# Eight-core chain of attention and MLP blocks: first-pair order, weight queue, early table loads, chunked row maximum and idle matmuls before norm transposes

## The diff under test

- SyncE's queue in L0 attention: the first pair's pieces of wk, wv, wq are issued between the chunks of the context, each with a semaphore of its own; the rest of these weights, Wo and the mask inputs come behind the first pair's `kx` copies. The MLP weights are issued behind the second pair's copies, in L0 and L3.
- The second pair's q and the first chunk of its k are made between the first pair's `rate` steps instead of behind them.
- In L0 the first chunk of the context is split ahead of the norm's second tile.
- `touch`, an activation on one column per partition into a tile that nobody reads, names the next function (Sqrt, Exp, Gelu, Silu, Sigmoid) where ScalarE has just used the last one. The Tanh of the gates moves from the start to behind the second values copy.
- The memory stage takes its row maximum over four chunks as they are scored, with a small reduction behind, instead of one pass over 1601 columns.
- Matmuls of the identity into PSUM that nobody reads stand in front of the norm's transposes: 6 of 128 columns in memory and in cross; in self 3 of 256 columns stand in front and 2 behind, where 4 stood behind.

```diff
+def touch(act, st, function):
+
+    act.activation(st.scratch[:, :], st.zero[:, :], function)
+
+
 def load_first(sp, st, io):
...
     sp.dma_start(st.ident[:, :], io["ident"]).then_inc(st.ident_loaded, 16)
-    sp.dma_start(st.gates[:, 0, :], io["gates"].to_broadcast([P, 4])).then_inc(st.gates_loaded, 16)
...
-def load_qkv_ahead(sp, st, io, n):
+def qkv_pieces(st, io, n):
...
     to_k, to_v = flat[:, 8 * D:12 * D], flat[:, 12 * D:16 * D]
-    first, others = st.qkv_first[n], st.qkv_loaded[n]
-    sp.dma_start(to_k[:, 0:P], wk[:, 0:P]).then_inc(first, 16)
-    sp.dma_start(to_v[:, 0:2 * P], wv[:, 0:2 * P]).then_inc(first, 16)
-    sp.dma_start(to_q[:, :, 0:P], wq[:, :, 0:P]).then_inc(first, 16)
-    return [(to_k[:, P:], wk[:, P:], others), (to_v[:, 2 * P:], wv[:, 2 * P:], others), (to_q[:, :, P:], wq[:, :, P:], others)]
-
-
-def load_qkv_rest(sp, rest):
-    for to, source, loaded in rest:
+    loaded, others = st.qkv_first[n], st.qkv_loaded[n]
+    first = [(to_k[:, 0:P], wk[:, 0:P], loaded["k"]), (to_v[:, 0:2 * P], wv[:, 0:2 * P], loaded["v"]),
+             (to_q[:, :, 0:P], wq[:, :, 0:P], loaded["q"])]
+    rest = [(to_k[:, P:], wk[:, P:], others), (to_v[:, 2 * P:], wv[:, 2 * P:], others), (to_q[:, :, P:], wq[:, :, P:], others)]
+    return first, rest
+
+
+def load_all(sp, pieces):
+    for to, source, loaded in pieces:
         sp.dma_start(to, source).then_inc(loaded, 16)
...
                 pe.wait_ge(g_copied, b + 2)
-                pe.wait_ge(maxed, 2 * b + qt + 1)
-                for c, w in SCORE_CHUNKS:
-                    ins = pe.matmul(ps_s[:, c:c + w], g_sb[par][:, qt * P:(qt + 1) * P], ctxT[par][:, c:c + w],
-                                    start=True, stop=True)
-                ins.then_inc(scored, 1)
+                for i, (c, w) in enumerate(SCORE_CHUNKS):
+                    n = len(SCORE_CHUNKS) * (2 * b + qt) + i
+                    if n >= len(SCORE_CHUNKS):
+                        pe.wait_ge(chunk_maxed, n - len(SCORE_CHUNKS) + 1)
+                    pe.matmul(ps_s[:, c:c + w], g_sb[par][:, qt * P:(qt + 1) * P], ctxT[par][:, c:c + w],
+                              start=True, stop=True).then_inc(scored, 1)
...
             def first():
+                keep_busy(pe, st, ps_gu, 6)
                 norm.tensor(pe)
...
             def rowmax(b, qt):
-                dve.wait_ge(scored, 2 * b + qt + 1)
                 dve.wait_ge(turned, NG * (2 * b + qt + 1))
                 dve.sem_inc(dve_passed, 1)
-                dve.tensor_tensor_reduce(out=probs[qt][:, :], in0=ps_s[:, 0:S], in1=zeros[:, :], scale=-1.0, scalar=BIG,
-                                         op0=ALU.add, op1=ALU.min, accum_out=negmax[:, qt:qt + 1]).then_inc(maxed, 1)
+                for i, (c, w) in enumerate(SCORE_CHUNKS):
+                    n = len(SCORE_CHUNKS) * (2 * b + qt) + i
+                    dve.wait_ge(scored, n + 1)
+                    dve.tensor_tensor_reduce(out=probs[qt][:, c:c + w], in0=ps_s[:, c:c + w], in1=zeros[:, c:c + w], scale=-1.0,
+                                             scalar=BIG, op0=ALU.add, op1=ALU.min, accum_out=parts[:, qt, i:i + 1])\
+                        .then_inc(chunk_maxed, 1)
+                dve.wait_ge(chunk_maxed, len(SCORE_CHUNKS) * (2 * b + qt + 1))
+                dve.tensor_reduce(negmax[:, qt:qt + 1], parts[:, qt, :], AX_X, ALU.min).then_inc(maxed, 1)
...
                 copy_u(B - 1)
+                touch(act, st, ACT.Sigmoid)
...
             if first:
+                ctxT = io["ctxT"].rearrange("a c s -> (a c) s")
                 load_first(sp, st, io)
+                pieces, rest = qkv_pieces(st, io, n)
                 for chunk, (c, w) in enumerate(EVEN_CHUNKS):
-                    sp.dma_start(st.ctxT[:, c:c + w], io["ctxT"].rearrange("a c s -> (a c) s")[:, c:c + w])\
-                        .then_inc(st.ctx_loaded[chunk], 16)
-                rest = load_qkv_ahead(sp, st, io, n)
-            if first:
+                    sp.dma_start(st.ctxT[:, c:c + w], ctxT[:, c:c + w]).then_inc(st.ctx_loaded[chunk], 16)
+                    load_all(sp, pieces[chunk - 1:chunk] if chunk else [])
+                sp.dma_start(mask_row_in, io["mask_row"].to_broadcast([P, S_EVEN // 4])).then_inc(masks_loaded, 16)
                 sp.dma_start(mask_in[:, :], io["mask"]).then_inc(masks_loaded, 16)
-                sp.dma_start(mask_row_in, io["mask_row"].to_broadcast([P, S_EVEN // 4])).then_inc(masks_loaded, 16)
-                masks.load(sp)
-                load_qkv_rest(sp, rest)
-                load_wo_ahead(sp, st, io, n)
-            load_mlp_ahead(sp, st, io, n)
+                sp.dma_start(st.gates[:, 0, :], io["gates"].to_broadcast([P, 4])).then_inc(st.gates_loaded, 16)
             for j in range(NJ):
...
                                      ko[j % 2][h][own(h), c:c + w].bitcast(F32)).then_inc(k_repeated[chunk], 16)
+                if first and j == 0:
+                    load_all(sp, rest)
+                    load_wo_ahead(sp, st, io, n)
+                    masks.load(sp)
+                if j == 1:
+                    load_mlp_ahead(sp, st, io, n)
...
                         make_v(0, FIRST_V_AT[chunk, h])
+                    if (chunk, h) == (2, 0):
+                        make_q(1)
+                    if (chunk, h) == (3, 1):
+                        make_k(1, 0)
             pe.wait_ge(consts_ready, 2 * HG)
...
                 more = j < NJ - 1
-                if more:
+                if j and more:
                     make_q(j + 1)
...
                         pv(j, tile)
-                    if more and k in K_AT:
+                    if more and k in K_AT and (j or k):
                         make_k(j + 1, K_AT[k])
...
             if first:
-                act.wait_ge(st.gates_loaded, 16)
-                act.activation(st.gates[:, 1, :], st.gates[:, 0, :], ACT.Tanh).then_inc(st.gates_ready, 1)
+                act.wait_ge(st.zero_ready, 1)
+                touch(act, st, ACT.Sqrt)
             def ctx_high(i):
...
             norm.root(act)
+            if first:
+                ctx_high(0)
             norm.first_tile(act)
...
             if first:
-                for i in range(CHUNKS):
+                for i in range(1, CHUNKS):
                     ctx_high(i)
...
             copy_k(0, 3)
-            for part in range(1, V_PARTS):
+            take_v(0, 1)
+            if first:
+                act.wait_ge(st.gates_loaded, 16)
+                act.activation(st.gates[:, 1, :], st.gates[:, 0, :], ACT.Tanh).then_inc(st.gates_ready, 1)
+            touch(act, st, ACT.Exp)
+            for part in range(2, V_PARTS):
                 take_v(0, part)
+            copy_q(1)
+            copy_k(1, 0)
             place_tops(0)
...
                 more = j < NJ - 1
-                if more:
+                if j and more:
                     copy_q(j + 1)
...
                         take_u(j - 1)
-                    if more and k in COPY_K_AT:
+                    if more and k in COPY_K_AT and (j or k):
                         copy_k(j + 1, COPY_K_AT[k])
...
                         place_tops(j + 1)
+            touch(act, st, ACT.Sqrt)
             take_u(NJ - 1)
...
+            if first:
+                dve.memset(st.zero[:, :], 0.0).then_inc(st.zero_ready, 1)
             norm.rows_ready(dve)
-            norm.second_tile(dve)
-            dve.wait_ge(x_hi_ready, 1)
-            dve.tensor_tensor(x_lo[:, :, :], st.XT[:, :, :], x_hi[:, :, :].bitcast(F32), ALU.subtract).then_inc(x_ready, 1)
             if first:
...
                     .then_inc(ctx_ready[0], 1)
+            norm.second_tile(dve)
+            dve.wait_ge(x_hi_ready, 1)
+            dve.tensor_tensor(x_lo[:, :, :], st.XT[:, :, :], x_hi[:, :, :].bitcast(F32), ALU.subtract).then_inc(x_ready, 1)
             split_k(0, 0)
...
+            keep_busy(pe, st, ps_st[0], 6)
             norm.tensor(pe)
...
                 take_v(g)
+            touch(act, st, ACT.Exp)
             for p in range(NP):
                 pair(p)
+            touch(act, st, ACT.Sqrt)
             take_u(NJ - 1)
...
             norm.scalar(act)
+            touch(act, st, ACT.Gelu)
             for t in range(FT):
...
                 act.activation(hid[:, t, :], ps_h[t % BANKS][:, 0:Q], ACT.Gelu).then_inc(hid_ready, 1)
+            if not last:
+                touch(act, st, ACT.Sqrt)
...
+            keep_busy(3)
             norm.tensor(pe)
-            keep_busy(4)
+            keep_busy(2)
             pe.wait_ge(st.self_loaded, 64)
...
             copy_projections(0)
+            touch(act, st, ACT.Exp)
             batch(B - 1, True)
+            touch(act, st, ACT.Sqrt)
...
             norm.scalar(act)
+            touch(act, st, ACT.Silu)
             for t in range(FT):
...
                 act.activation(act_g[t % 2][:, :], ps_g[t % 3][:, 0:Q], ACT.Silu).then_inc(silu_done, 1)
+            touch(act, st, ACT.Exp)
...
```

(15 more changed lines are left out.)

## The computation

```python
x = L0(x, ctx_1024, mask)     # gated cross attention, 16 heads x 64, and a Gelu MLP
x = L1(x, ctx_1024, ...)      # rms-norm causal self attention (16 x 16, rotary),
                              # cross attention (16 x 8), two-expert Silu MLP
x = L2(x, ctx_1024, ...)      # memory attention and a sigmoid gate, rms norm
x = L3(x, ctx_1024, mask)     # as L0, other weights

# L0 and L3
q = layernorm(x) @ Wq * 64 ** -0.5;  k, v = split(media @ Wkv)
attn = softmax(where(mask, q @ k.T, -inf));  x = x + tanh(gate) * (attn @ v) @ Wo
x = x + tanh(ff_gate) * gelu(layernorm(x) @ W1) @ W2
# L2
memory_proj = memory @ W_mem.T
attn = softmax(x @ memory_proj.T / sqrt(D));  memory_context = attn @ memory_proj
gate = sigmoid(concat(x, memory_context) @ W_gate.T + b);  x = rmsnorm(x + gate * memory_context)
```

## The kernel as it stood

| what | value |
|---|---|
| time, median of 3 runs | 834.77 us (830.31 to 843.47) |
| profiled execution's own time | 824.7 us |
| its span on the slowest core (core 2) | 822.9 us; the cores lie between 814.4 and 822.9 |
| PE, DVE, ACT, POOL busy | 83%, 56%, 50%, 38% |
| mean granted TensorE clock, core 2 | 0.909 |
| `kx` copies, 100.5 KB each | 128, median 2.2 us from issue to landing |
| `W` (MLP weights), 1024 KB each | 4, median 12.7 us to landing |

### Its profile

The page is one execution under the profiler, slowest core; times in us unless marked ns, Lnnn a source line. Parts: engine busy times, 40 slices in busy tenths (PEclk is TensorE's granted clock), DMA queues, the critical chain, the costliest instruction groups (busy, mean ns, idle before and its releaser), DMA issues. The chain is left out here.

```text
span 822.9 us, 12829 instructions; the slowest of 8 cores (814.4 to 822.9 us)
## 1 busy us (share of the span) xinstructions
PE 679.2 (83%) x4214; PEld 512.6 (62%) x4214; DVE 462.3 (56%) x1088; ACT 412.1 (50%) x792; POOL 311.5 (38%) x320
## 2 busy tenths in 40 slices
PE   4369999999986799378999859874789999999958
PEld 3247778777664577245555428643567777787646
DVE  3266876767852333568677322224646778777650
ACT  5146677766543156124656630122467666676532
POOL 5326676867610060420100000002437776767400
PEclk9589999999996899666999968997889999999988
DMA  7600111111102500152430010104411111111000
GB/s 166 216 22 21 42 41 32 31 31 33 41 1 102 198 18 1 52 65 29 47 39 9 1 42 11 54 40 129 116 30 32 31 32 41 42 31 41 11 1 14
DMA packets 21200, 39.81 MB, mean 48 GB/s; under 512 B 4752, under 2 KB 17040, under 8 KB 20368
## 3 DMA queue, kind: packets, MB, share of 16 engines
q1 hardware_dynamic: 21136, 38.99, 19.8%
HBM read 21.72 MB, written 0.26 MB: 27 GB/s over the span
## 5 line engine op out<-in xcount | busy, mean ns | idle before, releaser
L689 POOL TENSOR_TENSOR L_attn_sums<-L_attn_sums,L_attn_probs 128x512 f32<-128x512 f32 (+1 forms) x154 | 197.6, 1283 | 85.7 <-ACT L_attn_probs L1004 79.4
L1004 ACT ACTIVATE L_attn_probs<-L_attn_ps_s,bias 128x512 f32<-128x512 f32 (+1 forms) x208 | 139.8, 686 | 100.0 <-PE L_attn_ps_s L876 96.3
L875 PE MATMUL L_attn_ps_s<-L_attn_qx,L_attn_kx 128*128 128x256 f32 (+1 forms) x416 | 114.8, 301 | 10.4 <-ACT L_attn_probs L1004 5.8
L851 PE MATMUL L_attn_ps_x<-L_attn_kx,L_attn_qx 128*128 128x402 f32 x256 | 99.4, 398 | 21.1 <-issue 15.8
L876 PE MATMUL L_attn_ps_s<-L_attn_qo,L_attn_ko 128*128 128x256 f32 (+1 forms) x416 | 107.5, 283 | 0.0
L889 PE MATMUL L_attn_ps_u<-L_attn_probs,L_attn_v_sb 128*64 128x256 f32 (+1 forms) x832 | 100.5, 385 | 0.0
L875 PEld LDWEIGHTS L_attn_ps_s<-L_attn_qx,L_attn_kx 128*128 128x128 f32 (+1 forms) x416 | 77.6, 187 | 23.1 <-ACT L_attn_qo L993 8.0
L1090 DVE CUSTOM_DVE_ANT_0 Bw<-L_attn_ps_x,Bw 128x402 f32<-128x402 f32 x128 | 73.4, 573 | 28.3 <-PE L_attn_ps_x L851 25.1
L1090 DVE CUSTOM_DVE_ANT_0 L_attn_unread<-L_attn_ps_x,Bw 128x402 f32<-128x402 f32 x128 | 73.8, 576 | 24.2 <-PE L_attn_ps_x L851 20.9
L1080 DVE TENSOR_TENSOR L_attn_kx<-L_attn_ps_k,L_attn_ko 64x402 fp32r<-64x402 f32 x128 | 73.5, 574 | 21.1 <-ACT L_attn_ko L979 18.9
L851 PEld LDWEIGHTS L_attn_ps_x<-L_attn_kx,L_attn_qx 128*128 128x128 f32 x256 | 49.8, 198 | 46.3 <-issue 27.6
(11 more groups left out here) (287 smaller groups left out, 1196.6 us busy)
## 6 DMA issues: line engine op xcount, KB each, us to landing
L_attn_kx<-L_attn_ko SPq DMA_DIRECT2D x128, 100.5 KB, 2.2
W<-in_L_mlp_w SPq DMA_DIRECT2D x4, 1024.0 KB, 12.7
L_cross_kx<-A SPq DMA_DIRECT2D x32, 100.5 KB, 3.5
Bw<-in_L_w_wo SPq DMA_DIRECT2D x2, 1024.0 KB, 10.9
A<-in_L_w_wq SPq DMA_DIRECT2D x2, 896.0 KB, 11.1
A<-in_L_w_wk SPq DMA_DIRECT2D x2, 448.0 KB, 7.7
ctx_rows<-in_ctx SPq DMA_DIRECT2D x1, 832.0 KB, 7.4
ctxT<-in_ctxT SPq DMA_DIRECT2D x4, 201.0 KB, 4.7
```

What stands on the lines that cost most here:

```text
L689: eng.tensor_tensor(total, total, tile, ALU.add).then_inc(added_up, 1)
L851: pe.matmul(ps_x[n % 2][:, 0:w], qx[j % 2][:, at:at + P], kx[j % 2][h][:, c:c + w], start=True, stop=True).then_inc(rated, 1)
L875: pe.matmul(out, kx[j % 2][h][:, keys], qx[j % 2][:, cols], start=True, stop=False)
L1004: act.activation(probs[0:w, n % RING, :], ps_s[n % 2][0:w, :], ACT.Exp, bias=bias[0:w, k:k + 1]).then_inc(exped, 1)
```

## Expected

The prediction took the stages to run one behind the other, each bounded by its own last wait. Its terms, 12 + 4 + 9 + 3 = 28 us, took 834.8 us to 807 us, range 797 to 819.

## On the chip

Run time went down by 3.1%.

The changed kernel takes 810.54 us (median of 4 runs, 804.79 to 813.71), beside 833.08 us of the kernel before (830.31 to 843.47). The ratio is 0.969, with a 95% interval of 0.961 to 0.976; it goes by the executions in which no die lagged behind the other, so it is not quite the quotient of the two medians, 0.973.

A forecast was written before the change was run, and what follows sets the result against it.

The forecast's parts named there:

- The predicted 12 us: Start of L0 attention: issuing the small kx copies ahead of the big weight loads removes idle time, gaining 12 us.
- the forecast start: L0 attention: rates start near 22 us instead of 34.15, the earlier k piece and context chunk near 20.
- The wait that the new order makes: L0 attention: second pair's remaining weights, about 1.7 MB, arrive near 28 us, about when rates reach them; 1 us given back.
- The forecast failure case: Late weights stall second pair's q and first pair's rates 10 us, most table loads already hidden: 8 us left, 827 us.
- early q: L0 and L3 attention: making the second pair's q ahead of the first scores saves 1 us each.
- The MLP weights behind the copies in L3: L3 attention: issuing the MLP weights behind the copies saves another 1 to 2 us.
- The table loads: Six before norm roots, others before first exponentials of cross and both attentions: 9 loads, 11.5 us, less about 2: 9 us.
- the chunked maximum: Memory stage: taking the 1.83 us maximum, which runs twice, by chunks overlaps it with the scores, saving 3 us.
- The idle matmuls: They run while VectorE makes the norm and neither cost nor give more than 1 us; higher clock possible in cross.

## Looking back

### Why the prediction was right, and which of its terms were not

The prediction was 807 us, with a range of 797 to 819, and 0.86 for faster by over 2%. The measured median is 810.54 us, 22.5 us below the 833.08 of the kernel before.

**The main cause is the order of SyncE's queue in L0 attention.** Put alone on the kernel before, it takes that stage from 252.1 to 237.0 us (median over the cores), 15.1 us of the 32.5 that all stages together gain where no core is held at a granted clock of 0.81 (816.7 to 784.2 us). In the kernel before, the small copies of k stood behind megabytes of weights, and TensorE stood idle 12.9 us for them; the first rate (the matmul behind the row maxima) started at 34.15. In the changed kernel it starts at 21.26:

```profile
21.26 0.53 PE L872 MATMUL L_attn_ps_x<-L_attn_kx,L_attn_qx 128*128 128x402 f32 x2
```

Of the 15.1 us, about 14.0 are this earlier start (34.1 to 20.1, medians of the cores) and 1.3 the first exponential's table load, which went with the gates' Tanh that this order moved. The times of whole runs, 815.39 us beside 835.64, do not settle it by themselves (ratio 0.973 to 1.006 at 95%). With the queue put back in the changed kernel the first rate starts at 35.54 and L0 attention takes 246.2 instead of 236.1 us. So the queue is worth 10.1 us with the rest of the change and 15.1 us without it. The predicted 12 us lie between, and the forecast start (near 22, near 20 with the earlier pieces) was right: 18.5 to 21.3.

**The wait that the new order makes was mis-sized.** The prediction let the second pair's weights arrive near 28 us, about when the matmuls reach them, and took 1 us back. They are issued only behind the last copy, at 22.6 to 23.7, and the split of wq starts at 32.36 on the slowest core; TensorE waited 3.92 us for it and VectorE 4.89:

```profile
33.62 0.69 PE L836 MATMUL L_attn_ps_k<-L_attn_x_hi,L_attn_wq_hi 128*128 128x256 f32 x2 [3.92 <-POOL L_attn_wq_lo L739]
...
35.53 0.58 DVE L1125 CUSTOM_DVE_ANT_0 Bw<-L_attn_ps_x,Bw 128x402 f32<-128x402 f32 x1 [4.89 <-PE L_attn_ps_x L872]
```

The forecast failure case, a stall of 10 us, was right in kind and too large. The wait was paid back by more than the 1 us that the prediction gave to early q (making the second pair's q between the first pair's rates): it takes that work out of the first pair, and it lets VectorE's mask chain run ahead of GpSimd's first additions. The first pair then takes 24.5 us from its first exponential to the next pair's, where it takes 31.7 with the second pair's q back behind the rates. Of these 7.2 us, 4.2 are TensorE's wait for the mask chain, which is gone with early q (2.7 of it are the chain's own operations, see the section on the hardware); how the other 3 divide was not measured. With early q and without it L0 attention is the same within 0.2 us (236.1 and 236.3). So the forecast of 1 us for it in L0 was too much, and in L3, where no weights are late, 1 us was too little: it is 1.9 (220.5 to 218.6 us).

**The MLP weights behind the copies in L3 were over-sized.** 1 to 2 us were forecast; the kernel before with the new queue has 222.9 us in L3 attention beside 223.2, which is 0.3 us, within the noise. So the MLP weights hardly stood in the way of the copies there.

**The table loads: mechanism right, size a little high.** Nine loads of 1.28 us were counted on the path, less 2 for the touches, 9 us in all. With the touches taken out of the changed kernel the stages take 7.1 us more, 1.2 of them in memory and gate, where the granted clock makes the difference. Cross answers with 2.5 us for two loads, the L0 MLP, the experts and the L3 MLP with 1.4, 1.6 and 0.5; the two attention stages answer with nothing (0.8 us less and 0.1 us more). The step that failed is adding the first exponentials' loads of the attentions to the gain of early q and of the queue. Its reading of the kernel before was right: in L3 the copies of the second pair's q hold ScalarE until 600.54, though the first scores ended at 599.67, then comes the load, and the exponential right behind it. With early q these copies are gone from there, and without the touches the load runs beside the first scores:

```profile
598.99 1.55 ACT L970 ACTIVATE L_attn_qx<-L_attn_ps_k 64x256 fp32r<-64x256 f32 x4
600.55 1.28 ACT L1004 ACT_TABLE_LOAD   x1
601.85 0.69 ACT L1004 ACTIVATE L_attn_probs<-L_attn_ps_s,bias 128x512 f32<-128x512 f32 x1
...
575.32 1.28 ACT L1028 ACT_TABLE_LOAD   x1
```

The first three lines are of the kernel before, core 2, the last of the kernel without touches, core 1. There the first exponential starts at 576.62, 0.04 us behind the scores' fourth matmul; on the other cores the load holds it up by 0.5 us at most. In L0, without the touches, no load stands in front of the first exponential any more, since the one that the gates' Tanh brings at 20.47 serves for Exp too; that came with the Tanh's new place. The Trainium skill, "ScalarE: Activation LUTs", section "What ACT_TABLE_LOAD costs", gives about 1283 ns for a load of any set and some 1380 ns of draining beside it. The trace agrees on the first: all 16 loads took 1283 ns. The second does not show in cross, where the two loads on the path cost 2.5 us together, 1.3 each.

**Memory was right.** 3 us were forecast for the chunked maximum. The stage went from 30.4 to 26.6 us; between cores with 3.4 us at half the clock in it, it went from 29.8 to 30.1 down to 27.2 us, 2.6 to 2.9 us.

**The idle matmuls were mis-sized in memory.** They were to give at most 1 us. With them taken out self and cross are the same within 0.3 us, but memory takes 28.2 instead of 26.6 us: four of its eight cores fell to half the clock in the first 2.3 us of the stage, and no core of 40 did before 13.4 us in the five profiles of kernels that have them. The sum of the stages hides this (783.4 and 784.2 us), as it carries a noise of 1.6 us.

**What took 10 us back was not in the sum at all.** The terms make 28 us, and 32.5 were found where the clock is undisturbed. The medians differ by 22.5 only. (In a later round the changed kernel took 795.48 us beside 835.64 of the kernel before, 40.2 us less, and outside the predicted range.) In the profiled execution of 804.79 us the slowest core was granted 0.86 of the clock on average in L3 attention, with 126 us on end at 0.81, and took 231.1 us for it; core 3, on the other die, took 219.1 at 0.97. The two rows (stretch, length, busy us of PE, PEld, DVE, ACT, POOL, granted clock, DMA share, GB/s):

```profile
548.90:780.00 231.10, 214.83 (x1392) 168.90 (x1392) 155.64 (x392) 142.34 (x261) 132.26 (x130) 0.86 0.15 39
...
537.20:756.30 219.10, 200.86 (x1392) 158.12 (x1392) 154.91 (x392) 142.03 (x261) 132.58 (x130) 0.97 0.16 41
```

Another execution of the same kernel, without that level on any core, took 789.69 us. The kernel without the touches showed it too, on other cores. The kernel before with the new queue alone has neither early q nor the idle matmuls, and in three of its four executions cores 0 and 1 had a mean clock of 0.89 to 0.90, with 0.92 to 0.93 on most others; so neither part is needed for it. What brings it, and whether early q, the idle matmuls or fuller stages make it more frequent, stays open. The prediction landed near the measured median by luck in part: a gain that was forecast 4 us too small met a loss that was not forecast.

### What to carry to other kernels

When small copies that a matmul waits for share a queue with large loads, issue the copies first, and then ask where the loads that you moved back are first needed: here 12.9 us of idle went away and 3.9 us came back at the next consumer, because the loads were issued only behind the last copy, and that was known from the program. Name the next activation function as soon as the last one is done, and count only the loads that nothing else hides, after the other parts of the change: early q took the load in front of L3's first exponential off the path by itself. On eight cores compare stages of cores at the same granted clock before judging a change of a few per cent, since 126 us at 0.81 in one stage made the slowest core 12 us slower.

### What the runs showed of the hardware

**VectorE operations are held up by GpSimd's additions.** The kernel before, core 2 (start us, length us):

```profile
54.32 1.27 POOL L686 TENSOR_TENSOR L_attn_sums<-L_attn_probs 128x512 f32<-128x512 f32 x1 [7.19 <-ACT L_attn_probs L1004]
...
54.76 0.98 DVE L1719 TENSOR_SCALAR L_attn_inv_rows<-L_attn_u_sb 128x256 f32<-128x256 int32 x1
55.74 2.66 POOL L689 TENSOR_TENSOR L_attn_sums<-L_attn_sums,L_attn_probs 128x512 f32<-128x512 f32 x2
55.78 1.50 DVE L1720 TENSOR_TENSOR L_attn_inv_rows<-L_attn_u_sb,L_attn_inv_rows 128x256 f32<-128x256 int32 x1
57.31 1.24 DVE L1721 TENSOR_SCALAR L_attn_inv_rows<-L_attn_inv_rows 128x256 f32<-128x256 f32 x1
...
59.26 1.90 PE L1735 MATMUL L_attn_ps_u<-L_attn_rope_table,L_attn_sums 128*128 128x24 f32 x8 [3.88 <-DVE L_attn_sums L1723]
```

The same three operations in the changed kernel, core 4, where they run before GpSimd's first addition at 44.16:

```profile
42.50 0.29 DVE L1762 TENSOR_SCALAR L_attn_inv_rows<-L_attn_u_sb 128x256 f32<-128x256 int32 x1
42.83 0.42 DVE L1763 TENSOR_TENSOR L_attn_inv_rows<-L_attn_u_sb,L_attn_inv_rows 128x256 f32<-128x256 int32 x1
43.29 0.29 DVE L1764 TENSOR_SCALAR L_attn_inv_rows<-L_attn_inv_rows 128x256 f32<-128x256 f32 x1
```
